# Layer 2's aggregation of a graph attention layer in three f32r passes by half tiles, with a new order of work

**Profiler page.** The page is one execution under the profiler, slowest core; times in us unless marked ns, Lnnn a source line. Parts: engine busy times, 40 slices in busy tenths (PEclk is TensorE's granted clock), DMA queues, the critical chain, the costliest instruction groups (busy, mean ns, idle before and its releaser), DMA issues.

```text
span 2013.2 us, 38013 instructions
## 1 busy us (share of the span) xinstructions
PE 1874.7 (93%) x12736; PEld 1721.3 (85%) x12736; DVE 1638.7 (81%) x3546; ACT 1407.8 (70%) x2657; POOL 353.4 (18%) x426
## 2 busy tenths in 40 slices
PE   4788999999999999999999999999999999988865
PEld 3687999989899998989999998999989899987654
DVE  4365897979899897979889797888979798987945
ACT  1466777777777677777777777777777777766633
POOL 0111112122211112222211212121121222211000
PEclk8889999999999999999999999999999999999888
DMA  5162516254351615335161634525163442516101
GB/s 173 48 232 70 171 68 228 78 174 143 105 186 65 220 60 191 127 122 185 64 205 59 208 110 152 164 77 185 68 206 100 164 154 101 183 50 212 58 26 37
DMA packets 123333, 263.06 MB, mean 131 GB/s; under 512 B 13826, under 2 KB 30978, under 8 KB 123140
## 3 DMA queue, kind: packets, MB, share of 16 engines
q1 hardware_dynamic: 94468, 159.17, 23.5%
q0 software_dynamic: 28672, 101.47, 15.0%
HBM read 142.35 MB, written 118.23 MB: 129 GB/s over the span
## 4 chain that ended last, share of the span: by engine, by line
PE 78%; DMA 7%; DVE 7%; issue 3%; ACT 2%; SPq 1%; POOL 1%; POOLq 0%; DVEq 0%; ACTq 0%
PE pair L459 20%; PE pair L285 8%; PE pair L303 8%; PE pair L287 8%; PE pair L286 8%; PE pair L350 5%; PE pair L447 5%; PE pair L423 5%; PE pair L352 5%; PE pair L391 3%; DMA sums<-share 3%; PE pair L457 1%; DMA got<-sums,idx 1%; DMA out<-vb 1%; DVE above L631 1%
## 5 line engine op out<-in xcount | busy, mean ns | idle before, releaser
L459 PE MATMUL pair<-h,pt 128*128 128x256 f32 x2048 | 473.9, 385 | 0.0
L459 PEld LDWEIGHTS pair<-h,pt 128*128 128x128 f32 x2048 | 385.5, 193 | 51.0
L285 PE MATMUL pair<-wfh,o1h 128*128 128x258 f32 x1024 | 312.0, 305 | 20.3 <-DVE o1l L583 14.6
L287 PE MATMUL pair<-wfh,o1l 128*128 128x258 f32 x1024 | 290.8, 284 | 0.0
L286 PE MATMUL pair<-wfl,o1h 128*128 128x258 f32 x1024 | 290.8, 284 | 0.0
L303 PE MATMUL pair<-xf,w1f 128*128 128x256 f32 x1024 | 252.3, 392 | 20.9 <-DMA xf<-in_xT 13.0
L1256 POOL DMA_INDIRECT got<-sums,idx x128 | 140.0, 1094 | 561.1 <-DMA sums<-share 506.3
L303 PEld LDWEIGHTS pair<-xf,w1f 128*128 128x128 f32 x1024 | 192.7, 195 | 45.6 <-issue 21.7
L285 PEld LDWEIGHTS pair<-wfh,o1h 128*128 128x128 f32 x1024 | 195.3, 191 | 23.4 <-DVE o1l L583 16.3
L1091 ACT ACTIVATE xm<-xm,mn 128x1024 f32<-128x1024 f32 x128 | 146.7, 1146 | 91.7 <-DVE mn L734 91.1
L286 PEld LDWEIGHTS pair<-wfl,o1h 128*128 128x128 f32 x1024 | 196.6, 192 | 1.2
(11 more groups left out here) (129 smaller groups left out, 4486.5 us busy)
## 6 DMA issues: line engine op xcount, KB each, us to landing
sums<-share SPq DMA_DIRECT2D x256, 258.0 KB, 2.4
rows<-sorted_rows SPq DMA_DIRECT2D x128, 258.0 KB, 4.3
xf<-in_xT SPq DMA_DIRECT2D x64, 256.0 KB, 3.9
vb<-in_x SPq DMA_DIRECT2D x64, 256.0 KB, 2.8
out<-vb SPq DMA_DIRECT2D x64, 256.0 KB, 2.1
got<-in_adj SPq DMA_DIRECT2D x4, 512.0 KB, 10.3
sorted_rows<-rows,idx POOLq DMA_INDIRECT x128, 3.0
got<-sums,idx POOLq DMA_INDIRECT x128, 5.4
```

What stands on the lines that cost most here:

```text
L285: nc.tensor.matmul(dst, ah_, bh_, start=start, stop=False)
L287: return nc.tensor.matmul(dst, al_, bh_, start=False, stop=stop)
L459: mm = nc.tensor.matmul(bank[7][:, 0:O], pt[:, t % 2, c * P:(c + 1) * P], h2[:, c, 0:O], start=c == 0, stop=c == NT - 1)
```

**Timings so far.**

| | us |
|---|---|
| median of 3 runs | 2010.28 |
| profiled execution, its own time | 2015.0 |
| its span in the profile | 2013.2 |
| TensorE matmul busy | 1874.7 (93%) |
| VectorE busy | 1638.7 (81%) |
| ScalarE busy | 1407.8 (70%) |
| GpSimd busy | 353.4 (18%) |
| aggregation's matmuls (line 459), 2048 records, busy | 473.9 |
| three f32r passes of layer 1's projection (285, 286, 287), busy each | 312.0, 290.8, 290.8 |
| VectorE: layer 1's scaled rows (689) and layer 2's (751), busy each | 62.3, 61.9 |
| mean granted TensorE clock | 0.976 |

**Task.**

```python
def _gat(inp, adj_mask, W, a):
    h = jnp.matmul(inp, W)
    f1 = jnp.matmul(h, a[:F_, 0])
    f2 = jnp.matmul(h, a[F_:, 0])
    e = leaky_relu(f1[:, :, None] + f2[:, None, :], 0.2)
    if adj_mask is not None:
        e = jnp.where(adj_mask[None] > 0, e, NEG_INF)
    att = softmax(e, axis=2)
    return elu(jnp.einsum('bij,bjf->bif', att, h))

out = relu(x @ mlp1_w + mlp1_b);   residual = out
out = elu(_gat(relu(out), None, W_fc, a_fc)) + residual
out = relu(out @ mlp2_w + mlp2_b); residual = out
out = elu(_gat(relu(out), adj, W_hand, a_hand)) + residual
return layernorm(x + relu(out))
```

**Patch.** P and h2 are each split into a high and a low f32r part. For each half tile ScalarE copies the transposed bank into `pth` (`p_high`), VectorE subtracts it from the bank into `ptl` (`p_low`), and `agg` takes half a tile at a time with three passes to a block. The ring of P holds two halves (`SH`), where it held two tiles. h1 and h2 are evacuated with 1 added; the weights of a row sum to 1, so the aggregated rows have 1 added too. No scaled copy is then made ahead of elu: the scale goes into `exp1`, `elu1`, `exp2` and `elu2`, and the 1 is taken off where the residual is added. `v_parts` is cut in two, with its high part on ScalarE (`v_high`). `o1f` becomes a ring of 7 quarters (two batches, that is 8, before) and `got` one of 3 (4 before). Every engine's order in `body` is new.

```diff
+    SO, SG, SH = 7, 3, 2
-            def agg(b, t):
-                w.wait_ge(S["w2_done"], NT * b + t)
-                w.wait_ge(S["p_0"], NT * b + t + 1)
-                w.wait_ge(S["p_1"], NT * b + t + 1)
-                for m in range(KO):
-                    nc.tensor.transpose(bank[7][:, O + m * P:O + (m + 1) * P], o2f[:, m, t * P:(t + 1) * P], ident[:, :])
-                for c in range(NT):
-                    mm = nc.tensor.matmul(bank[7][:, 0:O], pt[:, t % 2, c * P:(c + 1) * P], h2[:, c, 0:O],
-                                          start=c == 0, stop=c == NT - 1)
-                mm.then_inc(S["pe_ag"], 1)
+            def agg(b, t, h):
+                if h == 0:
+                    w.wait_ge(S["w2_done"], NT * b + t)
...
+                w.wait_ge(S[("p_0", "p_1")[h]], NT * b + t + 1)
+                s = (2 * (NT * b + t) + h) % SH
+                for c in range(4 * h, 4 * h + 4):
+                    n = slice((c % 4) * P, (c % 4 + 1) * P)
+                    mm = mm3(bank[7][:, 0:O], pth[:, s, n], ptl[:, s, n], h2h[:, c, 0:O], h2l[:, c, 0:O],
+                             c == 0, c == NT - 1)
+                mm.then_inc(S[("pe_ag0", "pe_ag")[h]], 1)
...
+            def p_low(b, t, h):
+                s = (2 * (NT * b + t) + h) % SH
+                w.wait_ge(S[("ph_0", "ph_1")[h]], NT * b + t + 1)
+                sub(ptl[:, s, :], bank[6], f(pth[:, s, :]), ("p_0", "p_1")[h])
...
+            def p_high(b, t, h):
+                n = 2 * (NT * b + t) + h
+                w.wait_ge(S[("pe_ag0", "pe_ag")[(n - SH) % 2]], (n - SH) // 2 + 1)
+                w.wait_ge(S[("pe_pt0", "pe_pt1")[h]], NT * b + t + 1)
+                act.activation(pth[:, n % SH, :], bank[6], ACT.Copy).then_inc(S[("ph_0", "ph_1")[h]], 1)
...
+            def h2_low(b, t):
+                w.wait_ge(S["h2_hi"], NT * b + t + 1)
+                dve.scalar_tensor_tensor(h2l[:, t, :], bank[6 + t % 2][:, 0:C], 1.0, f(h2h[:, t, :]), ALU.add, ALU.subtract)\
+                    .then_inc(S["h2_done"], 1)
...
+            def v_high(b, s):
+                act.activation(scaled[:, 2, s % 2, :], rows[:, k, :], ACT.Copy, scale=rows[:, k, R - 1:R])\
+                    .then_inc(S["v_hi"], 1)
...
-                dve.tensor_scalar(qb[:, t % 2, :], bank[7][:, 0:O], rz2[:, t:t + 1], None, ALU.mult).then_inc(S["y2"], 1)
+                dve.reciprocal(rz2[:, t, :], zs[:, t, :]).then_inc(S["rz2_done"], 1)
...
-                dve.scalar_tensor_tensor(q, eb[:, t % 2, :], -1.0, q, ALU.add, ALU.max).then_inc(S["q2"], 1)
+                dve.scalar_tensor_tensor(q, bank[7][:, 0:O], rz2[:, t, 0:1], eb[:, t % 2, :], ALU.mult, ALU.max)\
+                    .then_inc(S["q2"], 1)
...
+                act.activation(e, bank[7][:, 0:O], ACT.Relu, bias=one1[:, 0:1], scale=rz2[:, t, 1:2]).then_inc(S["r2"], 1)
```

More of the change, by code:

```diff
@@ L172, in gnn_layer_kernel, with gathers, gathered @@
         live = range(B)
+        def gathers(i, tiles):
+            return 16 * len(range(i, tiles, SG))
+        def gathered(w, b):
+            for i in range(SG):
+                w.wait_ge(S[f"ld_g{i}"], gathers(i, NT * b))
         @block.sync
@@ L194, in store_u @@
                     return
-                for i in range(4):
-                    w.wait_ge(S[f"ld_g{i}"], 32 * b)
+                gathered(w, b)
                 w.wait_ge(S["st_zero"], 32)
@@ L213, in load_res @@
                     return
+                if b == 0 and c == 0:
+                    w.wait_ge(S["noD_done"], NT)
                 w.wait_ge(S[f"st_o{c % 2}"], 16 * (2 * b + c // 2))
@@ L246, in body @@
                 load_sorted(i + 3, 4)
+                store_out(i + 1, 1)
+                load_res(i + 1, 3)
                 store_v(i + 3, 0)
                 store_u(i + 3, 0)
-                load_x(i + 4, 2)
+                store_u(i + 3, 1)
                 store_v(i + 3, 1)
-                load_x(i + 4, 3)
+                store_u(i + 3, 2)
                 store_v(i + 3, 2)
-                store_u(i + 3, 1)
-                store_u(i + 3, 2)
+                store_v(i + 3, 3)
                 store_u(i + 3, 3)
-                store_v(i + 3, 3)
+                store_u(i + 3, 4)
                 store_v(i + 3, 4)
-                store_u(i + 3, 4)
+                store_u(i + 3, 5)
+                store_out(i + 1, 2)
+                load_res(i + 2, 0)
                 store_v(i + 3, 5)
@@ L463, in body @@
-            def body(i):
-                rest_u(i + 2, 5)
-                p_transpose(i + 1, 0, 1)
[L466 to L478, removed]
+                if h == 0:
+                    w.wait_ge(S["w2_done"], NT * b + t)
+                    for m in range(KO):
+                        nc.tensor.transpose(bank[7][:, O + m * P:O + (m + 1) * P], o2f[:, m, t * P:(t + 1) * P],
+                                            ident[:, :])
@@ new lines, in agg @@
+                w.wait_ge(S[("p_0", "p_1")[h]], NT * b + t + 1)
[5 more added lines that the diff above has]
+                mm.then_inc(S[("pe_ag0", "pe_ag")[h]], 1)
+            def body(i):
+                g2_spread(i + 1)
+                proj1(i + 3, 0, 1)
+                rest_u(i + 2, 6)
+                rest_v(i + 2, 6)
+                sums_u(i + 2, 7)
+                sums_v(i + 2, 7)
+                proj1(i + 3, 1, 0)
+                proj1(i + 3, 1, 1)
+                p_transpose(i + 1, 0, 0)
+                mlp1(i + 3, 2, 0)
+                p_transpose(i + 1, 0, 1)
@@ L479, in body @@
                 mlp1(i + 3, 2, 1)
                 proj1(i + 3, 2, 0)
-                p_transpose(i + 1, 2, 1)
+                agg(i + 1, 0, 0)
                 proj1(i + 3, 2, 1)
-                p_transpose(i + 1, 3, 0)
+                p_transpose(i + 1, 1, 0)
+                agg(i + 1, 0, 1)
                 proj1(i + 3, 3, 0)
+                p_transpose(i + 1, 1, 1)
+                proj1(i + 3, 3, 1)
+                agg(i + 1, 1, 0)
                 g_transpose(i + 2, 0)
-                agg(i + 1, 2)
+                mlp1(i + 3, 3, 0)
@@ L508, in body @@
[L508 to L517, removed]
+                p_transpose(i + 1, 3, 0)
+                agg(i + 1, 2, 1)
+                proj1(i + 3, 6, 1)
+                g_transpose(i + 2, 5)
@@ new lines, in body @@
+                proj1(i + 3, 7, 0)
+                g_transpose(i + 2, 6)
+                proj1(i + 3, 7, 1)
+                p_transpose(i + 1, 3, 1)
+                mlp2(i + 2, 1)
+                agg(i + 1, 3, 0)
+                p_transpose(i + 1, 4, 0)
+                agg(i + 1, 3, 1)
+                g_transpose(i + 2, 7)
+                f2_spread(i + 3)
+                mlp2(i + 2, 2)
+                p_transpose(i + 1, 4, 1)
+                agg(i + 1, 4, 0)
+                mlp1(i + 4, 0, 0)
@@ L529, in body @@
+                mlp1(i + 4, 1, 0)
+                mlp2(i + 2, 3)
+                p_transpose(i + 1, 5, 1)
+                agg(i + 1, 5, 0)
+                p_transpose(i + 1, 6, 0)
+                agg(i + 1, 5, 1)
+                mlp1(i + 4, 1, 1)
+                p_transpose(i + 1, 6, 1)
+                agg(i + 1, 6, 0)
+                p_transpose(i + 1, 7, 0)
+                agg(i + 1, 6, 1)
+                proj1(i + 4, 0, 0)
                 p_transpose(i + 1, 7, 1)
-                below(i + 3, 7)
@@ L545, in body @@
-                proj2(i + 2, 7)
-                sums_u(i + 3, 0)
-                rest_v(i + 3, 0)
+                sums_u(i + 3, 0)
+                sums_v(i + 3, 0)
+                rest_u(i + 3, 0)
+                rest_v(i + 3, 0)
+                sums_u(i + 3, 1)
+                proj2(i + 2, 1)
                 sums_v(i + 3, 1)
[L549 to L552, removed]
                 rest_u(i + 3, 1)
@@ L554, in body @@
                 sums_u(i + 3, 2)
+                rest_v(i + 3, 1)
+                proj2(i + 2, 2)
+                sums_v(i + 3, 2)
+                proj2(i + 2, 3)
+                rest_u(i + 3, 2)
                 rest_v(i + 3, 2)
                 sums_v(i + 3, 3)
-                rest_u(i + 3, 2)
-                g2_spread(i + 2)
+                sums_u(i + 3, 3)
+                proj2(i + 2, 4)
                 rest_v(i + 3, 3)
-                sums_u(i + 3, 3)
-                proj1(i + 4, 0, 1)
+                rest_u(i + 3, 3)
@@ L562, in body @@
+                proj2(i + 2, 5)
+                sums_u(i + 3, 4)
                 sums_v(i + 3, 4)
-                rest_u(i + 3, 3)
-                sums_u(i + 3, 4)
+                proj2(i + 2, 6)
+                rest_u(i + 3, 4)
                 rest_v(i + 3, 4)
                 sums_v(i + 3, 5)
-                rest_u(i + 3, 4)
                 sums_u(i + 3, 5)
-                p_transpose(i + 2, 0, 0)
+                proj2(i + 2, 7)
                 rest_v(i + 3, 5)
+                rest_u(i + 3, 5)
@@ L587, in o1_evac @@
                     return
-                w.wait_ge(S["g_f"], NT * (b - 1))
```

(242 more changed lines are left out.)

302 lines of the change are left out of this document (116 added, 186 removed).

**Effect.** New time over old: 1.0292, so slower.

The changed kernel took 2070.39 us (median of 4 runs, 2066.28 to 2080.39) against 2011.28 us beside it: ratio 1.0292, 95% interval 1.0253 to 1.0331. It is slower by some 59 us, where 1950 us was forecast.

The account below looks back on a forecast made before the run. TensorE was taken to bound the kernel, busy 1874.7 of 2013.2 us. Products save 70 us, new TensorE waits give back 10 to 15, so 1950 us, 1900 to 2010 in 8 of 10 cases; faster by over 0.2% 0.80.

Parts of the forecast that it names:

- TensorE is the bound, so a shorter product is a gain: Aggregation products on TensorE: three f32r passes replace f32, saving 52 to 108 us over 128 tiles, taken as 70.
- VectorE a little less, ScalarE about 1575 us: Load on the other engines: VectorE -273 and some +245 us; ScalarE +75 +91, 80% of the new span, not the bound.
- New waits of TensorE give back 10 to 15 us: TensorE waiting on the half tile chain and the sums stage was to cost 10 to 15 us of the gain.
- the chain through one bank: Each half tile's transpose, copy, subtraction and product run through one bank; a source of the 10 to 15 us of waits.
- a busier ScalarE: The sums stage waits on ScalarE, which has more to do; a source of the 10 to 15 us of new TensorE waits.
- The named danger: Subtraction for P's low part not hidden behind other products: 256 waits of 0.68 us, 175 us, ending near 2115; slower 0.14.

**Why the prediction was wrong.**

The main cause, stated outright: TensorE's own work became 56.9 us shorter, but it idled 121.7 us more, about half of that because the new order of the queues put, in three places, an operation that waits for a late event ahead of work that TensorE needed. With those three places changed, and the split, the arithmetic and the rings left as they are, the kernel took 2005.5 us, 0.995 of the time before, in place of 2070.4 us. So these three places turned a gain of 0.5% into a loss of 2.9%. In the profiled executions they account for 57.3 of the 121.7 us of idle time; the other 64.4 us are still there with all three moved (202.9 us idle, against 138.5 before), and their cause stays open.

- **TensorE is the bound, so a shorter product is a gain.** Right as far as it goes. The products were priced at 70 us saved; busy time fell by 56.9 us, so this term was somewhat too large. Each half tile starts with a pass that takes 0.20 and not 0.12 us, so 24 passes take 3.02 us at the median and not 2.86. In one period busy time went from 114.34 to 110.63 us.
- **VectorE a little less, ScalarE about 1575 us.** Right: 1630.6 (from 1638.7) and 1578.2 us.
- **New waits of TensorE give back 10 to 15 us.** This is the step that failed: idle time rose by 121.7 us. The prediction judged ScalarE and VectorE by their busy shares, 80% and unchanged, and the shares came out as forecast; it named the chain through one bank and a busier ScalarE as sources of waits, but looked at no single place of the new order. What it costs when the operation at the front of a queue waits is not in any busy share.
- **What the waits were.** The maximum over the partitions stood behind a power function on GpSimd and started 5.5 us late, with VectorE waiting in the middle of the ranks: with the two swapped alone the kernel took 2044.2 us. The store of the output stood behind the loads of sorted rows on the DMA queue: moved too, 2034.2 us (moved alone, 2061.8 us, a gain that its interval does not separate from none). An evacuation on ScalarE, which writes one quarter of layer 2's input from its bank, stood for 2 us a batch in wait of tile 5's products, with the high part of P for tile 6 behind it: moved too, 2005.5 us.
- **The named danger, that the subtraction could not be hidden (2115 us).** The measured time lies nearer to it than to the forecast, but the mechanism was not it. With the subtraction at its place and length but reading constant tiles, so that the bank was free without it, the kernel took 2071.5 us, no less than the changed kernel, though the transposes' wait on the subtraction, 29.3 us, was gone and only 5.7 us of waits on it were left at the products. With the true subtraction and the three places changed, the transposes waited 9.5 us for it in the whole run.
- **What stays open.** With the three moved, 2005.5 us is still some 55 us from the forecast 1950 us. TensorE idles about 5.7 us of a 115 us period, where it idled 0.7 us before. Filling one of those waits (24.4 us in all) with 1.44 us of other products in each batch gained nothing (2007.3 us). In one stretch of 20 us with the three moved, TensorE was busy 20.00, VectorE 19.47 and ScalarE 19.55 us, so that all three may set the pace there; no run tells which. Nor was the split run in the order of before, or the new order without the split, so what is left is not divided between the rest of the new order and the work that the split adds to ScalarE.

The Trainium skill, "PSUM — Partial Sum Buffer", section "Engine vs sequencer instructions", says that the queues of ScalarE, VectorE and GpSimd are strict first in, first out. The trace agrees: ScalarE idled 1.97 us at the evacuation, to 1022.07 us, while the copy behind it, whose transposes had ended at 1020.61 us, did not start.

**What to carry to other kernels.**

When a change comes with a new order, cost the order on its own: for each engine and DMA queue, look for an operation that waits for a late event and has work behind it for which the bound engine waits. Test a suspected queue by moving one operation; here three moves of one to three lines each were worth 65 us, more than the 57 us of work that the arithmetic saved. A list of waits names candidates only: one wait of 29 us, removed, gained nothing; of one that was filled, half came back as another; and the longest wait of a line, 3.9 us a batch, lay where the bound engine stayed busy.

**What the runs showed of the hardware.**

On GpSimd the maximum over all partitions and the two operations of `rstd` (a sum, then a power function) lie some 6 to 7 us apart when one follows the other, with nothing shown that the later one waits for. In the changed kernel the maximum comes second and starts 5.9 us late on average (82.3 us in 14 batches). In the kernel before `rstd` comes second, 7.0 us late (98.1 us in 14 batches), where VectorE waits 0.6 us for it in the whole run. Behind a gather, in the changed kernel, `rstd` starts after 0.03 us. One batch of the kernel before:

```profile
978.94 1.32 POOL L1234 PARTITION_ALL_REDUCE fall<-fmx  x1 [30.89 <-DVE fmx L608]
980.13 0.18 POOL L1236 MEMSET rows<- 128x8 f32 x1
987.24 0.18 POOL L1264 TENSOR_TENSOR rst<-bmv,epsc 128x2 f32<-128x2 f32 x1 [6.93 <-issue]
```

The Trainium skill, "GPSIMD Engine Reference", section "2.1 Instruction dispatch", gives approximately 6 us for the first call of a freshly loaded kernel, with no visible instruction in the profile. The gap here has that size, and comes back in every batch; no run shows what fills it.

The granted TensorE clock fell after an idle stretch: it was 0.78 of full speed from 920 to 925 us in the changed kernel, so part of that slice at 1.2 in place of 2.4 GHz, after a slice in which TensorE was busy for 2.17 of 5 us. The mean over the profiled execution was 0.966, 0.976 before, and 0.977 with all three operations moved (0.971 to 0.977 over the seven runs).
